# Eight of sixteen attention tiles moved behind the last gate and up product, with the weight loop begun ahead of x's second half

### What does this kernel compute?

```python
xn = _layernorm(x, axis=-1)
# attention: a product with a block masked weight
attn = jnp.einsum('bsk,nk->bsn', xn, weight * elem_mask)
# feed forward, 512 -> 1376 -> 512
xq = nvfp4_qdq(x2[:, up_reorder_index], SEL_UP)          # x2 = xn as rows
wg = nvfp4_qdq(w_gate[:, up_reorder_index], SEL_UP)
wu = nvfp4_qdq(w_up[:, up_reorder_index], SEL_UP)
h = jax.nn.silu(xq @ wg.T) * (xq @ wu.T)
hq = nvfp4_qdq(h[:, down_reorder_index], SEL_DOWN)
wd = nvfp4_qdq(w_down[:, down_reorder_index], SEL_DOWN)
out = hq @ wd.T * mlp_output_scale + x2 @ lr_A @ lr_B
return x + attn + out
```

### What does the change do?

The attention tiles 0 to 7 stay in the weight loop, one to a pass. The tiles 8 to 15 are computed between the last gate and up product and the first down product (`attn_late`). By then x in SBUF has been overwritten by its quantised form, so the normalised x of these tiles is read back from DRAM, as is the split attention weight; their results go through two buffers and are added to the output in DRAM (`attn_late_out` on ScalarE, `add_attn` on GpSimd). The weight loop no longer waits for the second half of x: its first four passes also normalise, turn and split two tiles of x each, and the copies of the last six turned weight tiles stand in the passes 4 to 6. The gathers of x groups 2 and 3 and of the third weight chunk, which stood in one run behind the loop, are now spread two to a pass over the first six `pair0` passes. The layout of the split x goes by tile, and some buffers get other homes.

```diff
-    EARLY = 5
-    FIRST = [("w", j) for j in range(8)] + [("x", t) for t in range(3)] + [("mask", 0)] + [("x", t) for t in range(3, NT)]
+    FIRST = [("w", j) for j in range(8)] + [("x", 0), ("mask", 0)] + [("x", t) for t in range(1, NT // 2)]
+    SECOND = [("w", j) for j in range(8, 16)] + [("x", t) for t in range(NT // 2, NT)] + [("w", j) for j in range(16, NW)]
+    EARLY = NT // 2
...
+            store_x(0)
+            store_x(1)
+            store_w(2)
+            store_w(3)
+            sp.wait_ge(s_w1l, 1)
+            sp.dma_start(acc_dram[0:4].rearrange("a p n -> p a n"),
+                         w1.rearrange("p s k n -> p (s k n)").bitcast(F32).rearrange("p (a n) -> p a n", a=4)
+                         ).then_inc(s_w1st, 16)
+            store_x(2)
+            store_x(3)
+            store_w(4)
+            store_w(5)
+
+            for t in range(EARLY):
+                sp.wait_ge(a_acc, t + 1)
+                sp.dma_start(out_rows[t], x_raw[:, t, :]).then_inc(a_st, 16)
             sp.dma_start(wd_raw, w_down.rearrange("(c p) f -> p c f", p=P)).then_inc(s_wdl, 16)
             for f in range(FT):
                 n = P if f < FT - 1 else FL
                 sp.wait_ge(s_wdc, f + 1)
                 sp.dma_start(wdt_dram[f * P:f * P + n, :], wd_bounce[f % 4][0:n, :]).then_inc(s_wds[f % 4], 16)
+
+            sp.wait_ge(s_w1st, 16)
+            sp.dma_start(keep[:, :].rearrange("p (a n) -> p a n", a=3),
+                         acc_dram[0:3].rearrange("a p n -> p a n")).then_inc(s_aw, 16)
+            sp.wait_ge(h_mm, 2 * NT)
+            sp.dma_start(w1_tail, acc_dram[3]).then_inc(s_aw, 16)
+            for g in range(2, NG):
+                sp.wait_ge(h_mm, 2 * NT + (g + 1) * NT // NG)
+                for k in range(KT):
+                    sp.dma_start(xt[:, g * NT // NG:(g + 1) * NT // NG, k, :, :].rearrange("p t s n -> p t (s n)"),
+                                 xt_dram[g][k * P:(k + 1) * P, :].rearrange("p (t n) -> p t n", t=NT // NG)
+                                 ).then_inc(s_xl[g], 16)
...
             overall(3, awg, gwg)
             overall(4, awu, gwu)
             overall(2, aos, gos)
-            overall(0, ax, gx)
-            pool.wait_ge(s_wTs[2], 16)
             gather_x(0)
+            pool.wait_ge(s_wTs[2], 32)
             pool.wait_ge(s_wTs[3], 16)
             pool.wait_ge(s_wmax, 4)
             gather_w(1)
-            pool.wait_ge(s_wTs[4], 16)
-            pool.wait_ge(s_wTs[5], 16)
-            pool.wait_ge(s_wmax, 6)
-            gather_w(2)
+            overall(0, ax, gx)
             pool.wait_ge(w_rows, CJ[1])
             gather_x(1)
-            gather_x(2)
-
...
@@ -471,14 +501,26 @@
                 dequantised(QW, j, qa[2], small[2], NBX, qd[2])
                 if not last:
                     x_scaled_back(2 * i + 3, 1)
-            for i in range(KT):
-                pair0(i)
+            def some(i):
                 if i == 0:
+                    pool.wait_ge(s_xst[2], 16 * KT)
+                if i == 2:
                     pool.wait_ge(QT.P, NT // NG)
                     pool.wait_ge(s_xst[3], 16 * KT)
-                gather(x_turned[3][:, i, :], xt_dram[3], uix[:, i:i + 1], s_xg[3])
-            with pool.Fori(KT, NT // 2 - 1) as i:
+                if i == 4:
+                    pool.wait_ge(s_wTs[4], 16)
+                    pool.wait_ge(s_wTs[5], 16)
+                    pool.wait_ge(s_wmax, 6)
+                for k in (i % 2 * 2, i % 2 * 2 + 1):
+                    if i < 4:
+                        n = 2 + i // 2
+                        gather(x_turned[n][:, k, :], xt_dram[n], uix[:, k:k + 1], s_xg[n])
+                    else:
+                        gather(wt[2][:, k, :], wt_dram[2], uix[:, k:k + 1], s_wTg[2])
+            for i in range(NT // 2 - 1):
                 pair0(i)
+                if i < 6:
+                    some(i)
             pair0(NT // 2 - 1, last=True)
...
+            def add_attn(t):
+                pool.wait_ge(a_acc, t + 1)
+                g.dma_start(out_rows[t], la[t % 2], accum_op=ALU.add).then_inc(b_st[t % 2], 16)
+
             pool.wait_ge(s_xadd, 64)
-            for t in range(1, NT):
+            for t in range(EARLY, NT - 2):
+                add_attn(t)
+            h_scaled_back(1)
+            add_attn(NT - 2)
+            add_attn(NT - 1)
+            h_scaled_back(2)
+            for p in range(2):
+                pool.wait_ge(b_st[p], 16 * (NT - EARLY) // 2)
+            for t in range(3, NT):
                 h_scaled_back(t)
-                if t >= 3:
-                    add(t - 3)
+                add(t - 3)
             for t in range(NT - 3, NT):
...
+            def second_turns(i0, i1):
+                for i in range(i0, i1):
+                    if i >= 2:
+                        consumed(*SECOND[i - 2])
+                    first_turn(*SECOND[i])
+
...
+            for i, (n, t) in enumerate(FIRST):
+                if i >= len(RING):
+                    consumed(*FIRST[i - len(RING)])
+                first_turn(n, t)
+                if n == "x" and t >= 6:
+                    if t == 6:
                         pe.wait_ge(s_wm, 1)
-                    k = t - 4
-                    for c in range(KT):
-                        m = nc.tensor.matmul(ps[:, 1 + k, c * P:(c + 1) * P], aw[:, c, k * P:(k + 1) * P], ident[:, :],
-                                             start=False, stop=(c == KT - 1))
-                    m.then_inc(s_w1f, 1)
-                if n == "x" and t > 8 and t % 2:
-                    q = (t - NT // 2) // 2
-                    if not q:
-                        pe.wait_ge(s_w1l, 1)
-                    attn(q, q % 2)
-
-            def w_first(j):
-
-                if j >= 10:
-                    pe.wait_ge(s_wTc, j - 1)
-                g0, count, _ = WG[group_of(j)]
-                if j == g0:
-                    pe.wait_ge(s_wl[group_of(j)], 16 * count)
-                turn4(ps[:, 5 + j % 2, :], w_raw[:, j, :]).then_inc(s_wT, 1)
+                    for k in (2 * t - 12, 2 * t - 11):
+                        for c in range(KT):
+                            m = nc.tensor.matmul(ps[:, 1 + k, c * P:(c + 1) * P], aw[:, c, k * P:(k + 1) * P],
+                                                 ident[:, :], start=False, stop=(c == KT - 1))
+                        m.then_inc(s_w1f, 1)
+            pe.wait_ge(n_lo, NT // 2)
+            second_turns(0, 8)
...
-            pe.wait_ge(n_lo, NT)
             w_turn(0, 0, 0)
             w_turn(1, 1, 7)
-            attn(EARLY - 1, (EARLY - 1) % 2)
             for j in range(J0):
-                attn(EARLY + j, (EARLY + j) % 2)
-                for q in range(J0 + 2 * j, min(J0 + 2 * j + 2, NW)):
-                    w_first(q)
+                if j < 7:
+                    second_turns(8 + 2 * j, 10 + 2 * j)
+                if j == 1:
+                    pe.wait_ge(s_w1l, 1)
+                if j:
+                    attn(j - 1, (j - 1) % 2)
                 pe.wait_ge(QW.kept, min(j + 1, J0 - 1))
                 pe.wait_ge(QW.a, min(j + 1, J0 - 1))
                 if j + 2 < J0:
@@ -673,15 +719,13 @@
                     pe.wait_ge(s_ident, 1)
                     pe.wait_ge(s_xg[0], 16 * KT)
                     x_rows(0, 0)
-                    attn(NT - 3, 1)
                 turn_back(QW, j, qd[j % 2], 1)
 
 
             x_rows(1, 0)
-            attn(NT - 2, 0)
+            attn(EARLY - 1, 1)
             pe.wait_ge(QW.lo, J0)
             turn_back(QT, 0, qd[0], 1)
-            attn(NT - 1, 1)
             pe.wait_ge(s_wTc, NW)
 
             def pair0(i, g=0, last=False):
...
+            def attn_late(t, p):
+                if t >= EARLY + 2:
+                    pe.wait_ge(a_acc, t - 1)
+                for k in range(KT):
+                    m = three(ps[:, p, :], xcol(t, 0, k), xcol(t, 1, k), w1_late(0, k), w1_late(1, k),
+                              k == 0, k == KT - 1)
+                m.then_inc(a_mm, 1)
+
+            pe.wait_ge(h_mul, 3 * NT - 1)
+            pe.wait_ge(s_aw, 48)
+            for t in range(EARLY, NT):
+                if t % 4 == 0:
+                    pe.wait_ge(s_xl[t // 4], 16 + 16 * KT)
+                attn_late(t, t % 2)
+            pe.wait_ge(a_acc, NT)
             down(0, 0, 0)
             down(1, 1, 1)
...
             w_max(5)
-            norm_low(12)
             v.wait_ge(s_wmax, 6)
             halves = wmx[:, 0:6].rearrange("p (c m) -> p m c", m=2)
             V.tensor_reduce(awg, halves[:, 0, :], AX.X, ALU.max).then_inc(s_amax[3], 1)
             V.tensor_reduce(awu, halves[:, 1, :], AX.X, ALU.max).then_inc(s_amax[4], 1)
+            v.wait_ge(s_w1f, KT)
+            V.tensor_reduce(aw1, w1p, AX.X, ALU.max, apply_absolute_value=True).then_inc(s_amax[1], 1)
+            scale_and_shift(1)
             v.wait_ge(s_small, 32)
             V.tensor_reduce(aos, osc[:, :], AX.X, ALU.max, apply_absolute_value=True).then_inc(s_amax[2], 1)
```

(165 more changed lines are left out.)

34 lines of the change are left out of this document (14 added, 20 removed).

### Where does the old version spend its time?

How to read it: one execution, slowest core, us unless ns; L and a number is a source line. 1 busy time by engine, 2 the same in 40 slices (tenths; PEclk the granted TensorE clock), 3 DMA queues, 4 the chain that set the end, 5 groups by cost and what they waited for, 6 DMA issues and landing times.

```text
span 572.7 us, 7520 instructions
## 1 busy us (share of the span) xinstructions
PE 483.3 (84%) x2574; PEld 268.3 (47%) x2574; DVE 400.7 (70%) x670; ACT 210.3 (37%) x361; POOL 134.4 (23%) x137
## 2 busy tenths in 40 slices
PE   5680789996399999999999897999945499999993
PEld 2470446653155555545555444666632144444431
DVE  2497768866167778756766777687569999999710
ACT  1552455754033444334323121223223444444310
POOL 6731000427122321100034200000000344444430
PEclk9956789999599999999999997999986799999997
DMA  8997041599500000001234960000002478888872
GB/s 268 381 399 255 0 148 73 155 361 408 229 20 18 19 18 1 0 1 73 88 110 129 184 110 2 0 1 1 2 0 50 83 127 138 135 138 143 137 121 31
DMA packets 74250, 65.25 MB, mean 114 GB/s; under 512 B 51472, under 2 KB 56592, under 8 KB 74224
## 3 DMA queue, kind: packets, MB, share of 16 engines
q1 hardware_dynamic: 64416, 37.90, 23.5%
q0 software_dynamic: 9808, 27.01, 19.4%
HBM read 32.19 MB, written 25.36 MB: 100 GB/s over the span
## 4 chain that ended last, share of the span: by engine, by line
PE 66%; DVE 13%; issue 9%; ACT 4%; POOL 4%; DMA 3%; POOLq 0%; SPq 0%; ACTq 0%
PE ps L529 19%; PE ps L530 19%; PE ps L531 19%; PE ps L520 7%; POOL RH L408 2%; DVE amx L926 2%; POOL RH L423 1%; DMA RH<-in_L_ffn_w_up_dram,dix 1%; PE ps L639 1%; DMA gate_up_turned_dram<-store 1%; DVE ps L1275 1%; DVE wmx L921 1%; DVE RW L1016 1%; PE ps L592 1%; DMA RX<-RX 1%
## 5 line engine op out<-in xcount | busy, mean ns | idle before, releaser
L529 PE MATMUL ps<-RW,RX 128*128 128x512 f16 (+1 forms) x448 | 164.5, 367 | 3.8 <-ACT RH L1395 2.9
L530 PE MATMUL ps<-RW,RX 128*128 128x512 f16 (+1 forms) x448 | 164.2, 366 | 0.0
L531 PE MATMUL ps<-RW,RX 128*128 128x512 f16 (+1 forms) x448 | 163.7, 365 | 0.0
L529 PE MATMUL ps<-RD,RX 128*128 128x512 f16 x176 | 68.4, 389 | 22.9 <-DMA RX<-RX 21.5
L1064 DVE SCALAR_TENSOR_TENSOR RH<-ps,sc,RH 128x512 f32 (+2 forms) x48 | 32.6, 680 | 52.7 <-ACT RH L1489 52.7
L530 PE MATMUL ps<-RD,RX 128*128 128x512 f16 x176 | 68.3, 388 | 0.0
L531 PE MATMUL ps<-RD,RX 128*128 128x512 f16 x176 | 68.2, 388 | 0.0
L531 PEld LDWEIGHTS ps<-RW,RX 128*128 128x128 f16 (+1 forms) x448 | 44.5, 99 | 46.2 <-issue 2.7
L529 PEld LDWEIGHTS ps<-RW,RX 128*128 128x128 f16 (+1 forms) x448 | 44.5, 99 | 45.4 <-ACT RH L1395 3.3
L530 PEld LDWEIGHTS ps<-RW,RX 128*128 128x128 f16 (+1 forms) x448 | 44.5, 99 | 41.3 <-issue 1.9
L1489 ACT ACTIVATE RH<-ps,sc 128x512 f32<-128x512 f32 (+2 forms) x48 | 30.8, 641 | 89.7 <-PE ps L531 89.7
(11 more groups left out here) (146 smaller groups left out, 683.6 us busy)
## 6 DMA issues: line engine op xcount, KB each, us to landing
RH<-in_L_attn_data_dram SPq DMA_DIRECT2D x8, 512.0 KB, 10.7
x_turned_dram<-RX SPq DMA_DIRECT2D x16, 256.0 KB, 4.8
out_dram<-RH SPq DMA_DIRECT2D x16, 256.0 KB, 6.7
out_dram<-in_L_attn_data_dram POOLq DMA_DIRECT2D x4, 1024.0 KB, 15.4
out_dram<-RX POOLq DMA_DIRECT2D x16, 256.0 KB, 4.1
gate_up_turned_dram<-RH SPq DMA_DIRECT2D x3, 1024.0 KB, 11.1
RD<-in_L_ffn_w_down_dram SPq DMA_DIRECT2D x1, 2752.0 KB, 18.1
w_down_turned_dram<-RH SPq DMA_DIRECT2D x10, 256.0 KB, 2.2
```

Source lines behind the costliest of these rows:

```text
L529: nc.tensor.matmul(dst, lh, rh, start=first, stop=False)
L530: nc.tensor.matmul(dst, lh, rl, start=False, stop=False)
L531: return nc.tensor.matmul(dst, ll, rh, start=False, stop=last)
```

### How fast was the old version?

| what | value |
|---|---|
| median of 3 runs | 573.68 us (573.61 to 575.63) |
| profiled execution | 574.55 us, span 572.7 us |
| TensorE busy (matmul) | 483.3 us, 84% of the span |
| VectorE busy | 400.7 us, 70% |
| ScalarE busy | 210.3 us, 37% |
| GpSimd busy | 134.4 us, 23% |
| mean granted TensorE clock | 0.929 |
| adding one result tile to the output (256 KB), issue to landing | 4.1 us, median of 16 |

### What was predicted before the run?

The prediction saw TensorE left waiting behind the weight loop, on GpSimd's chain of waits, and near the end for h's overall maximum. It summed 573.7 - 20 + 5 = 558.7 and said 557 us, range 545 to 568 us.

### Did it help?

Faster: a run takes 3.0% less time than it did.

The kernel after takes 555.40 us (median of 4 runs, 552.35 to 560.02) against 573.64 us before (median of 4 runs, 569.56 to 575.63): a ratio of 0.9698, with a 95% interval of 0.9607 to 0.9788. The profiled execution of after took 552.35 us, the fastest of its four, and has a span of 550.5 us.

The account below looks back on a forecast made before the run.

Parts of the forecast that it names:

- The stall behind the weight loop: Behind the weight loop, TensorE stalls about 17 us, from 135 to 153; spreading the gathers takes them off the chain.
- the full DMA engines: In the 15 us from 135, TensorE is busy for 3.85 us, with the DMA engines full.
- The loop ends at about the same time: Weight loop: first tile 10 us earlier, given back by four passes with two x tiles each.
- the two attention tiles that leave the stretch behind the loop: 12 matmuls of 0.22 us or 2.6 us each leave, half counted; together with the stall 20 us.
- The late tiles, 5 us: Near the end, eight late tiles take about 25 us against 14.21 us idle; down products start about 5 us later.
- two buffers held by their adds, and ScalarE's order: Two buffers, each held for a 4.1 us add, and ScalarE's order stretch the late tiles from 21 to about 25 us.
- The sum: Whole kernel: 573.7 - 20 + 5 = 558.7 us; the loop may gain a little, so 557 us.

### Why was the prediction right, and where its steps missed?

The prediction was 557 us with a range of 545 to 568 us; 555.4 us were measured, 18.2 us less than before, where it had summed up 15 us and said 17. **The main cause of the measured gain is that GpSimd's run of twelve gathers, and a cost of its own that stood behind it, left the path.** With that part of the change alone the kernel took 558.5 us against 572.2 us, 13.7 us less; with all the rest of the change and the gathers in one run it took 567.6 us, 4.6 us less. The two add up to the whole, within intervals of some 4 and 2 us either way.

- **The stall behind the weight loop: right in place, near in size, half right in cause.** The prediction put TensorE's stall at 17 us and called for the gathers to leave the chain. Its own figures do not give that: 18 us, from 135 to 153, less the 3.85 us in which TensorE worked are 14.2 us. In the trace VectorE had the operand ready at 136.2 us and GpSimd began its product at 151.8 us, so 15.6 us were to be had. But the gathers themselves account for only 5.9 us of this, until 142.1 us. The other 9.7 us are a wait of GpSimd's own ahead of its first tensor operation after an all-reduce, the operation with which it takes a maximum over the partitions. The prediction quoted this wait as a part of the gathers' chain and pointed at the full DMA engines. With one tiny GpSimd product put ahead of the gathers, and all twelve gathers left in their run, the kernel took 564.8 us instead of 572.2 us, and the product behind them began without any wait while the DMA engines were as full as before (share 1.03 from 135 to 150 us). With the gathers spread the DMA engines were full as well from 135 to 140 us (share 1.07), and TensorE did not stall. The tiny product itself waited 7.2 us; why the wait behind the gathers was longer is not shown.
- **"The loop ends at about the same time": this step failed.** The prediction let the weight loop begin 10 us earlier and lose all of it in the four passes that carry two x tiles each; for the two attention tiles that leave the stretch behind the loop it counted 2.6 us. The loop began 17.8 us earlier, at 64.0 instead of 81.8 us, and 6.7 us of this were lost on the way: GpSimd's first operand was ready 11.1 us earlier. What the two attention tiles gave of this was not measured apart. So up to GpSimd's first product 26.5 us were gained in the trace and not 20.
- **The late tiles, 5 us: the term was too small, and its cause was wrong.** The prediction had the eight late attention tiles take 25 us where TensorE had been idle for 14.2 us, and the down products start 5 us later; 25 less 14.2 is 10.8, and it gives no reason for the 5. The 25 us were near: from the last gate and up matmul to the first down product it takes 23.7 us. From the last SiLU to the second down product it took 30.6 us before and 38.3 us after, 7.7 us more. The prediction blamed two buffers held by their adds, and ScalarE's order. With a buffer for each result, so that ScalarE waits for no add, the kernel took 557.8 us: nothing came back. 4.5 us are the same wait ahead of a first tensor operation: before, it passed while GpSimd waited for VectorE anyway; after, six adds stand between the all-reduce and the product, and it begins only behind the last of them. A tiny GpSimd product ahead of the adds, with own buffers, brought the kernel to 549.5 us, and the product then began 0.1 us after its operand. Some 2.4 us more lie in transposes that run beside two adds (6.2 us from VectorE's end to the second down product after, 3.7 us before). Moving those two adds away sped these transposes up, but then the next ones ran beside the adds and a later product of GpSimd waited for them, and the time stayed at 549.4 us. TensorE's pause ahead of the second down product, with a granted clock of about 0.5 behind it, is no part of the difference: it was 7.3 us before (clock 0.54 from 450 to 455 us) and is 7.6 us after (0.50 from 430 to 435 us).
- **The sum was right in part by luck, because errors cancelled.** Up to GpSimd's first product the change gave 6.5 us more than forecast, and the late tiles took 2.7 us more. Another 3.4 us of the gain in the traces, between and behind these stretches, was not followed up; against that, the two profiled executions lie 4.0 us further apart than the medians by which the change is judged.

The Trainium skill, GPSIMD Engine Reference, section 2.1 (Instruction dispatch), says that the first call of a freshly loaded GpSimd routine pays a load of about 6 us (5.95 us measured there) and that no instruction shows for it in a profile. The traces here agree with that as the least: 6.1 to 11.0 us, as "issue" and never as an instruction, and here it shows again at later switches between all-reduces and tensor operations. That these waits are such a load is not shown by any run.

### What carries over to other kernels?

An idle time of some 6 to 11 us that the profile puts to nothing, on GpSimd ahead of the first tensor operation after an all-reduce, was a cost of the switch in this kernel; ahead of the all-reduce after tensor operations one of 6 us shows too. It is paid in program order, so DMAs that GpSimd issues between the all-reduce and the operation can push it onto the path; a tiny operation of the new kind, put where GpSimd waits anyway, takes it off (ahead of the twelve gathers it gave 7.3 us, with one line of code). And when work is moved into an idle stretch, ask of every engine that it touches, down to the one that only issues its DMAs, what used to happen there unseen.

### What did the runs show of the hardware?

The cost of the switch was not expected, nor that it comes back at later switches. Idle time of GpSimd ahead of the operation, with its operand ready: 6.12 us for the all-reduce behind the gathers of w_down in the kernel after, and 6.39 us in the kernel before; 7.21, 7.65 and 7.61 us for the tiny products of the three runs that have one; 9.77 and 11.00 us for products behind twelve gathers (of the 11.00 us the last 10.6 with the operand ready). The timeline of GpSimd of the kernel after shows the first:

```profile
279.72 1.19 POOL L444 DMA_INDIRECT RD<-w_down_turned_dram,dix  x1 [0.30 <-issue]
287.03 0.38 POOL L441 PARTITION_ALL_REDUCE sc<-sc  x1 [6.12 <-issue]
```

The all-reduce of these rows had its operand from 261.7 us on. It stood behind eleven gathers in every run, and no run took them away, so that this wait belongs to the switch and not to the gathers is argued from the others and not shown by itself.

Between gathers or adds and tensor operations alone there is no such cost: in the timeline of the kernel after, products between the gathers of the `pair0` passes are all released by VectorE. That the longest two of these waits fell into stretches with the DMA engines at a share of about 1 is seen, but whether that made them longer was not tried. The other fact is the transposes: the same step took 3.7 and at most 4.0 us with no add beside it, and 6.2, 6.2 and 7.7 us with two.
